# Bulk loads cut into rows of about 2 KB, one field selected by four one-hots in tiles 1 to 3, and new engine orders in a recommendation tower

### What is the reference?

```python
e = jnp.stack([tbl_0[ids[:, 0]], tbl_1[ids[:, 1]], ...], axis=1)      # 512 x 50 x 16
gram = jnp.einsum('bid,bjd->bij', e, e)
z = gram[:, _I_IDX, _J_IDX]                                           # 512 x 1225
h = jnp.concatenate([z, dense_ctx], axis=1)                           # 512 x 1241
h = jnp.maximum(h @ W_top1 + b_top1, 0.0)                             # 512 x 512
h = jnp.maximum(h @ W_top2 + b_top2, 0.0)                             # 512 x 256
y = h @ W_top3
```

### What does the change do?

`FROM` goes from 2 to 1, so one field is selected by four one-hots in tile 1 as well, and one gather of 94 goes away. The small tables and W1 lie in DRAM so that each row of a load is contiguous and short; `wide` is loaded in three parts, W1 in 12 and the 12,500-row table in four, with rows of at most 2,560 bytes. The 12,500-row table is loaded before the wait for tile 1's one-hots and not behind it. The quotients are stored between the second and the third part of the small tables. Each engine's order is written anew.

```diff
--- before.py
+++ after.py
@@ -22,7 +22,7 @@
 BIG = 4
 PARTS = 4
 BR = 25
-FROM = 2
+FROM = 1
 SMALL = [f for f in range(F) if ROWS[f] <= R * P]
 LARGE = [BIG] + [f for f in range(F) if ROWS[f] > R * P and f != BIG]
 SLOTS = SMALL + LARGE
@@ -245,29 +245,42 @@
             sp.dma_start(ids_sb[:, NL:], ids[:, NL:]).then_inc(ids_loaded, 16)
             sp.dma_start(consts[:], consts_in).then_inc(consts_loaded, 16)
 
-            for n, (a, b) in enumerate(TABLE_PARTS):
-                sp.dma_start(table[:, a:b, :], small.rearrange("p (s c) -> p s c", s=NS)[:, a:b, :]
+            def load_table(n):
+
+                a, b = TABLE_PARTS[n]
+                sp.dma_start(table[:, a:b, :], small.rearrange("(s p) c -> p s c", p=P)[:, a:b, :]
                              ).then_inc(tables_loaded[n], 16)
 
+            def load_wide(t):
+
+                for a, b in wide_groups(t):
+                    sp.dma_start(wide[:, t % 2, P * a:P * b], quotients[t:t + 1, P * a:P * b].to_broadcast([P, P * (b - a)])
+                                 ).then_inc(wide_loaded[t], 16)
+
+            load_table(0)
+            load_table(1)
             sp.wait_ge(quot_ready, 1)
             by_field = quotients.rearrange("t (s b) -> s t b", s=NQ)
             sp.dma_start(by_field[0:NS], quot_t[0:NS, :].rearrange("s (t b) -> s t b", t=TILES)).then_inc(quot_stored, 16)
+            load_table(2)
+            load_table(3)
             sp.wait_ge(big_ready, 1)
             sp.dma_start(by_field[NS:NQ, FROM:], quot_t[W:W + PARTS, P * FROM:].rearrange("s (t b) -> s t b", b=P)
                          ).then_inc(quot_stored, 16)
             sp.wait_ge(quot_stored, 32)
-            sp.dma_start(wide[:, 1, 0:NS * P], quotients[1:2, 0:NS * P].to_broadcast([P, NS * P])
-                         ).then_inc(wide_loaded[1], 16)
-            sp.dma_start(wide[:, 0, :], quotients[2:3].to_broadcast([P, NQ * P])).then_inc(wide_loaded[2], 16)
-            sp.dma_start(w1_sb[:], w1.rearrange("p (c n) -> p c n", c=CH)).then_inc(w1_loaded, 16)
+            load_wide(1)
+            load_wide(2)
+            for c in range(CH):
+                sp.dma_start(w1_sb[:, c], w1.rearrange("(c p) n -> p c n", p=P)[:, c]).then_inc(w1_loaded, 16)
             for side in range(2):
                 sp.dma_start(z[SIDE * side + WIDE:SIDE * (side + 1)], extra[side:side + 1, 0:2]).then_inc(extra_loaded[0], 16)
             sp.dma_start(w2_sb[:], w2.rearrange("(k p) n -> p k n", p=P)).then_inc(w2_loaded, 16)
             sp.dma_start(b2_sb[:], b2).then_inc(w2_loaded, 16)
             sp.dma_start(w3_sb[:], w3.to_broadcast([P, H2])).then_inc(w2_loaded, 16)
+            for i in range(PARTS):
+                sp.dma_start(table_big[:, i], big.rearrange("(i p r) d -> p i (r d)", i=PARTS, r=BR)[:, i]).then_inc(big_loaded, 16)
             sp.wait_ge(onehot_ready, NBC + NWC)
-            sp.dma_start(wide[:, 1, :], quotients[3:4].to_broadcast([P, NQ * P])).then_inc(wide_loaded[3], 16)
-            sp.dma_start(table_big[:], big.rearrange("(i p r) d -> p i (r d)", i=PARTS, r=BR)).then_inc(big_loaded, 16)
+            load_wide(3)
             for t in range(2, TILES):
                 sp.wait_ge(sums_made, t - 1)
                 for side in range(2):
@@ -332,7 +345,7 @@
                 a, b = wide_groups(t)[u]
                 n = NWC * (t - 1) + u
                 if u == 0:
-                    act.wait_ge(wide_loaded[t], 16)
+                    act.wait_ge(wide_loaded[t], 16 * NWC)
                     if t >= 2:
                         act.wait_ge(rows_made, first_unit(t - 1))
                 nc.scalar.activation(onehot[:, t % 2, a:b, :],
@@ -426,52 +439,52 @@
 
             onehots_first()
             onehots(1, 0)
+            onehots(1, 1)
+            shift(0)
+            place_lower(0)
+            onehots(1, 2)
+            raise_mid(0)
+            spread_mid(0)
             clear(blocks[:, 1]).then_inc(zeroed[1], 1)
-            place_lower(0)
-            shift(0)
-            onehots(1, 1)
...
@@ -657,95 +670,99 @@
             fold(0, 0)
             pick(0, 1)
             fold(0, 1)
-            picks(0, 2, 4)
-            folds(0, 2, 4)
-            picks(0, 4, 6)
+            pick(0, 2)
+            fold(0, 2)
+            pick(0, 3)
+            fold(0, 3)
+            pick(0, 4)
             fold(0, 4)
+            pick(0, 5)
+            fold(0, 5)
             pick(0, 6)
-            folds(0, 5, 7)
+            fold(0, 6)
...
@@ -790,7 +807,7 @@
                 m = first_unit(t) + NSC
                 pe.wait_ge(rows_used, m - 1)
                 pe.wait_ge(onehot_ready, NBC + NWC * t)
-                pe.wait_ge(big_loaded, 16)
+                pe.wait_ge(big_loaded, 16 * PARTS)
                 for i in range(PARTS):
                     ins = nc.tensor.matmul(psm[:, m % 2, 0:BR * D], onehot[:, t % 2, NS + i, :], table_big[:, i, :],
                                            start=(i == 0), stop=(i == PARTS - 1))
@@ -841,7 +858,7 @@
                 for n in range(2):
                     pe.wait_ge(y_copied[n], 2 * (t + 1))
                 if t == 0:
-                    pe.wait_ge(w1_loaded, 16)
+                    pe.wait_ge(w1_loaded, 16 * CH)
                 else:
                     pe.wait_ge(h1t_ready, t)
                 if t != 1:
@@ -921,51 +938,59 @@
             broadcast(4)
             select(0, 3)
             broadcast(5)
-            selections(0, 4, 6)
+            select(0, 4)
             broadcast(6)
-            selections(0, 6, NSC)
-            selections(1, 0, 4)
+            selections(0, 5, NSC)
+            selections(1, 0, 5)
             product_y(0)
-            selections(1, 4, 8)
-            product_x(0, 0, YS)
-            select(1, 8)
+            selections(1, 5, 7)
             layer0 = first_layer(0)
             chunks(layer0, 2)
-            selections(2, 0, 2)
+            select(1, 7)
             chunks(layer0, 1)
+            select(1, 8)
+            select_big(1)
+            select(2, 0)
+            chunks(layer0, 1)
+            select(2, 1)
+            product_x(0, 0, YS)
             select(2, 2)
+            chunks(layer0, 2)
+            select(2, 3)
+            chunks(layer0, 2)
+            select(2, 4)
             chunks(layer0, 1)
-            select(2, 3)
...
@@ -1026,9 +1051,9 @@
         "ids_t": ids[:, :, columns].transpose(2, 1, 0).reshape(W + PARTS, B),
 
         "extra": dense.reshape(2, CH, TILES, P).transpose(0, 2, 1, 3).reshape(2, TILES * CH * P),
-        "small": np.stack(packed, 1).reshape(P, NS * R * D),
+        "small": np.concatenate(packed, 0),
         "big": big.reshape(PARTS * P * BR, D),
-        "w1": w1[weight_rows()].reshape(P, CH * H1),
+        "w1": w1[weight_rows().T.reshape(-1)],
         "w2": a["W_top2"],
         "b2": a["b_top2"][None],
         "w3": a["W_top3"].reshape(1, H2),
```

More of the change, by code:

```diff
@@ L428, in _ @@
             onehots(1, 0)
-            clear(blocks[:, 1]).then_inc(zeroed[1], 1)
-            place_lower(0)
-            shift(0)
-            onehots(1, 1)
-            spread_mid(0)
-            raise_mid(0)
-            onehots(1, 2)
+            onehots(1, 1)
[4 more added lines that the diff above has]
+            spread_mid(0)
+            clear(blocks[:, 1]).then_inc(zeroed[1], 1)
+            unload_y(0)
+            spread_late(0, 0, YS)
             onehots(2, 0)
-            unload_y(0)
+            onehots(2, 1)
             raise_late(0, 0, YS)
-            spread_late(0, 0, YS)
-            onehots(2, 1)
+            unload_x(0, 0, CH)
             place_lower(1)
-            unload_x(0, 0, CH)
-            raise_mid(1)
-            spread_mid(1)
             shift(1)
             onehots(2, 2)
+            hidden(0)
+            spread_mid(1)
+            raise_mid(1)
             onehots(3, 0)
-            hidden(0)
+            onehots(3, 1)
             unload_y(1)
@@ L451, in _ @@
             raise_late(1, 0, YS)
-            place_lower(2)
             unload_x(1, 0, CH)
             shift(2)
-            onehots(3, 1)
+            place_lower(2)
+            onehots(3, 2)
+            raise_mid(2)
             spread_mid(2)
-            raise_mid(2)
-            onehots(3, 2)
+            hidden(1)
             unload_y(2)
-            hidden(1)
+            raise_late(2, 0, YS)
             spread_late(2, 0, YS)
+            unload_x(2, 0, CH)
             place_lower(3)
             shift(3)
-            raise_late(2, 0, YS)
-            unload_x(2, 0, CH)
+            raise_mid(3)
             spread_mid(3)
-            raise_mid(3)
             hidden(2)
             unload_y(3)
+            raise_late(3, 0, CUT)
             spread_late(3, 0, CUT)
-            raise_late(3, 0, CUT)
             unload_x(3, 0, CH - TAIL)
+            spread_late(3, CUT, YS)
             raise_late(3, CUT, YS)
-            spread_late(3, CUT, YS)
             unload_x(3, CH - TAIL, CH)
@@ L659, in _ @@
             fold(0, 1)
```

(128 more changed lines are left out.)

### Where does the old version spend its time?

The page is one execution under the profiler, slowest core; times in us unless marked ns, Lnnn a source line. Parts: engine busy times, 40 slices in busy tenths (PEclk is TensorE's granted clock), DMA queues, the critical chain, the costliest instruction groups (busy, mean ns, idle before and its releaser), DMA issues.

```text
span 235.9 us, 3098 instructions
## 1 busy us (share of the span) xinstructions
PE 125.1 (53%) x1253; PEld 112.4 (48%) x1253; DVE 91.6 (39%) x159; ACT 70.3 (30%) x101; POOL 90.1 (38%) x98
## 2 busy tenths in 40 slices
PE   0862303002003030030041299999999999999995
PEld 0751202001002020020031298999799988898994
DVE  7532101003001020000280388978886975655411
ACT  7642003600000050000092072493568025133210
POOL 4777777777777777777740000000000000000000
PEclk9996555555555555555555569999999999999999
DMA  5779700000000000000008000000000000000000
GB/s 160 259 275 431 274 6 7 8 7 6 7 7 6 7 7 7 6 10 7 6 5 306 1 0 3 4 0 5 0 3 0 0 5 1 3 3 0 3 3 0
DMA packets 6141, 10.88 MB, mean 46 GB/s; under 512 B 2148, under 2 KB 5189, under 8 KB 5997
## 3 DMA queue, kind: packets, MB, share of 16 engines
q1 hardware_dynamic: 3119, 9.91, 11.5%
q0 software_dynamic: 3008, 0.78, 3.6%
HBM read 10.65 MB, written 0.03 MB: 45 GB/s over the span
## 4 chain that ended last, share of the span: by engine, by line
PE 47%; another core or an unknown queue 33%; issue 13%; DVE 3%; ACT 2%; DMA 1%; SPq 0%; DVEq 0%
PE p L836 15%; PE psm L784 12%; PE gram L810 5%; PE gram L829 4%; PE pt L901 3%; PE psm L836 2%; PE psm L795 2%; PE gram L836 1%; DVE fixed L532 1%; PE pt L890 1%; DMA ids_t_sb<-in_ids_t 1%; PE pt L766 1%; DVE picked L543 1%; ACT blocks L211 1%
## 5 line engine op out<-in xcount | busy, mean ns | idle before, releaser
L784 PE MATMUL psm<-table,onehot 128*128 128x160 f32 x208 | 43.9, 364 | 88.7 <-issue 54.3
L784 PEld LDWEIGHTS psm<-table,onehot 128*128 128x128 f32 x208 | 37.4, 235 | 92.2 <-issue 55.9
L543 DVE TENSOR_TENSOR picked<-psm,mask 128x480 f32<-128x480 f32 (+1 forms) x36 | 22.8, 636 | 115.8 <-remote 86.8
L293 POOL DMA_INDIRECT moving<-tbl,ids_sb x48 | 45.5, 948 | 14.6 <-issue 14.6
L288 POOL DMA_INDIRECT moving<-tbl,ids_sb x46 | 44.4, 965 | 16.1 <-issue 13.7
L836 PE MATMUL p<-z,w_sb 128*128 128x128 f32 x312 | 39.0, 276 | 0.0
L836 PEld LDWEIGHTS p<-z,w_sb 128*128 128x128 f32 x312 | 37.1, 192 | 0.7 <-issue 0.7
L211 ACT COPY blocks<-mcols 32x384 f32<-32x384 f32 (+3 forms) x15 | 13.0, 865 | 41.6 <-DVE mcols L592 36.6
L532 DVE TENSOR_REDUCE fixed<-picked 128x48 f32<-128x480 f32 (+1 forms) x36 | 21.7, 622 | 0.2
L226 ACT COPY z<-gram 63x384 f32<-63x384 f32 (+1 forms) x18 | 7.8, 436 | 38.6 <-PE gram L810 23.7
L810 PE MATMUL gram<-blocks,scols 128*63 128x48 f32 x256 | 11.1, 242 | 12.8 <-issue 12.8
(11 more groups left out here) (57 smaller groups left out, 90.8 us busy)
## 6 DMA issues: line engine op xcount, KB each, us to landing
w_sb<-in_w SPq DMA_DIRECT2D x1, 3072.0 KB
wide<-quotients SPq DMA_DIRECT2D x2, 960.0 KB
moving<-tbl,ids_sb POOLq DMA_INDIRECT x94
wide<-quotients SPq DMA_DIRECT2D x1, 832.0 KB
table_big<-in_big SPq DMA_DIRECT2D x1, 800.0 KB
table<-in_small SPq DMA_DIRECT2D x1, 720.0 KB
table<-in_small SPq DMA_DIRECT2D x1, 640.0 KB
w_sb<-in_w SPq DMA_DIRECT2D x1, 512.0 KB
```

What stands on the lines that cost most here:

```text
L293: nc.gpsimd.indirect_dma_start(moving[:, t, XS + n, 0:D], None, tables[HALF + n], bass.IndirectOffsetOnAxis(ap=large_ids[:, t, HALF + n:HA ...
L543: nc.vector.tensor_tensor(picked[:, m % 3, 0:k], psm[:, m % 2, 0:k * R * D].rearrange("p (f r d) -> p f d r", r=R, d=D), mask[:, t, a:b, : ...
L784: ins = nc.tensor.matmul(psm[:, m % 2, (f - a) * R * D:(f - a + 1) * R * D], onehot[:, t % 2, f, :], table[:, f, :], start=True, stop=True)
```

### How long did it take before?

| | |
|---|---|
| time, median of 3 runs | 238.37 us (237.24 to 238.44) |
| the profiled execution's own time | 237.84 us |
| its span | 235.9 us |
| busy: PE, PEld, DVE, ACT, POOL | 125.1, 112.4, 91.6, 70.3, 90.1 us |
| mean granted clock of TensorE | 0.747 |
| indirect gathers | 94 |

### What did the forecast say?

With the stall gone, indirect gathers bound the kernel: the last landing about 121.5 us, plus 14.7 us behind it, is 136; 2 us between span and time and 5 us for imperfect orders give 143 us, range 137 to 243.

### Faster or slower?

Run time went up by 3.0%.

The kernel after takes 244.83 us (median of 10 runs, 244.06 to 246.36) against 238.05 us for the kernel before in the same comparison: 1.0298 times as long, 95% interval 1.0269 to 1.0326. It is slower by 6.8 us. The profiled execution took 244.2 us with a span of 242.4 us. Every ratio in this document leaves out the executions over 1.5% above the fastest of their kernel, and every list of runs has them all: in one later set the kernel before gave 237.8 to 245.5 us.

The account below looks back on a forecast made before the run.

Parts of the forecast that it names:

- TensorE stalls from about 14 to 135 us and is full behind that: TensorE's whole span: start-up fine until 14 us, almost nothing finished until 135 us, then 30.00 of 30.00 us busy.
- The stall comes from how large rows of bulk loads meet the matmuls: TensorE's stall during wide and w1 loads: rows of 2.5 KB or less had slightly better than even odds to end it.
- Without the stall the pace of the gathers bounds the kernel: GpSimd's indirect gathers, one each 1.25 us: the last starts at 118.9 us, lands about 121.5; the kernel takes 143 us.
- The rival: TensorE's stall comes from total load, ends unchanged, and the full stage grows by 2.85 us: 241 us; slower given 0.33.

### Why was the prediction wrong?

The prediction said 143 us, faster, for a kernel that takes 244.8 us against 238.1. Here tile 0's "turn" is VectorE's transpose of its columns, its "first product" is the dot products of the fields gathered first (product_y), and a "pick" is VectorE's reading of one group of selected rows. The main cause of the measured loss is that the stall of TensorE (it finishes one 128x160 matmul in 2.8 us, and one in about 0.3 us behind the stall), which both kernels have until about 131 to 135 us, no longer hides tile 0's turn and first product. In the kernel before, VectorE turned tile 0's mid columns at 117.3 us and the product was over at 137.2 us, 2.3 us behind the stall's end. In the kernel after the turn came at 133.4 us and the product was over at 142.1 us. These 4.9 us are most of the 6.5 us between the two spans, and in nine profiles of kernels with 93 or 94 gathers the time behind that product varies less (97.7 to 100.9 us in eight of them, 102.9 in one) than its end does, from 137.1 to 146.8 us.

- *TensorE stalls from about 14 to 135 us and is full behind that.* Right, and read correctly from the trace: 11.2 us between two picks for four matmuls, at 7 GB/s of DMA, and 30.00 busy us of 30.00 later.
- *The stall comes from how large rows of bulk loads meet the matmuls, so smaller rows have a good chance to end it.* This is the step that failed. It rested on the stall beginning while DMA was busy. With the new loads alone the kernel took 1.0028 times the time of before (0.9993 to 1.0064), and the stall ended at 134.98 us where it had ended at 134.91. With the bulk loads held back until tile 0 was selected, the fourth pick was late still (16.0 us; 17.3 in the kernel before, 13.6 without the gathers) and the time 238.15 us. With the gathers left out and the bulk loads as they were, there was no stall and the kernel took 131.0 us. With 48 gathers for 94 it ended by 70.8 us and the kernel took 185.7. The stall needs GpSimd's indirect gathers, and by these runs the size of the bulk rows has no part in it.
- *Without the stall the pace of the gathers bounds the kernel, so 143 us.* Not tested by this change, since the stall stayed. No run has all the gathers and no stall.
- *The rival: the stall returns and ends at the same time, and the time is 238.4 + 2.85 = 241 us.* The stall did stay (total load is not its reason either, by the run with the loads held back), but the sum is short of the measured time by 3.8 us. It took the work behind the stall as fixed and added one product to it. What it left out is which work is inside. The kernel after reaches tile 1's first pick at 109.7 us, the second at 125.8, and the third at 132.8 only because the stall ends; its new order puts the turn behind the third, the old one behind the second. An estimate from the run of the new loads alone, where tile 1's second pick fell at 123.8 us, 2.0 us ahead of 125.8, and the product was over at 137.5: with the old order this execution would have had its product done at about 137.5 too. The product of FROM = 1 itself is the smaller term: behind tile 0's first product the kernel after takes 1.6 us more than the kernel before. With it taken out again and the new orders kept, the kernel still took 244.4 us, 1.0224 times before.

Loads, FROM = 1 and orders do not add up: loads with FROM = 1 in the old orders cost 3.1%, loads with the new orders at FROM = 2 cost 2.2%, and all three 3.0%; the new orders with the old loads were not run. A cost that is paid once, for missing the end of the stall, would look like this, but no run isolates it. A second way to miss the end is seen in the profiles: where tile 0's third pick came by 13.5 us, the ninth came between 72 and 108 us, and where it came at 15.6 us or later, the ninth came at 125.7 us or later and the product at 143.8 or later, in either order. That includes an execution whose instructions up to that pick are those of the kernel before, and the kernel after itself is on both sides: two profiles of it have the ninth pick at 92.9 and 131.2 us. In between lies the profile of the new loads and orders at FROM = 2, with the ninth pick at 107.6 us: tile 1's second and third pick came back to back at 134.9 us, so there the order cost some 0.6 us, and the product ended at 143.1 all the same. A selection takes 1 to 2 us ahead of the stall and 16.8 us in it, so what is not done at the start is paid for many times over. This fits the wide spread of single runs, but for the runs without a profile it was not shown.

Not settled: that the order alone costs the kernel after its 4.9 us. With the turn moved ahead of tile 1's second pick the kernel after ran in 241.75 us once, below all its other runs (244.06 and more, none taken beside it), but three more runs took 248.8 to 251.2. Putting the late order into the kernel before gave a ratio of 1.0155 with an interval from 0.9978 to 1.0332. Nor is it settled why no run with FROM = 1 in the old orders came below 245.4 us. Why no run of the kernel after came below 244.06 us, while most of the kernel before lie near 238, is open with that. Nor is it known what the gathers do to TensorE. Their instructions and transfers need not be under way for it: from 66 to 69 us in the run with 48 gathers, and from 124 to 131 us in the kernel after, GpSimd was idle and DMA moved nothing, and TensorE was still slow. What outlasts the gathers was not found.

The Trainium skill, in "SBUF — State Buffer", section "Who interferes with whom", states that "DMA never contends with a compute engine", and that the one contention is a port pair shared by VectorE and GpSimd. The traces agree as to transfers: inside the stall of the kernel before, TensorE was let one 48-column matmul through each 2.1 us with DMA at a share of 0.98 (126 to 128 us) and at 0.00 (130 to 132 us) alike, and with the gathers left out it worked without a gap from 30 us on. So the hold that the gathers have on TensorE is not to be taken for a contest of this kind.

### What carries over to other kernels?

When an engine goes slow, ask what else runs through the whole slow stretch and stops near its end, and not only what was busy at its start: here GpSimd's row ran to 121 us while the first bulk loads were over at 30. Leaving out one suspect, with its signals kept, tells in one run whether it is needed. Then look past the suspect's own end: here, in the kernel after, the slow stretch went on to about 131 us, with GpSimd idle from 119.6 and DMA from 121. A stretch that ends at a time set by another engine is a container: count what each engine's fixed order puts inside it, for an order that moves one short dependent chain past its end can pay for the whole chain, however little work was added. And where a microsecond at the start is multiplied like this, compare many runs, or pair each time with its profile, ahead of believing an order to be better.

### What did the runs show of the hardware?

- TensorE, while GpSimd issued 64-byte-row gathers one each 1.25 us, completed one 128x160 fp32 matmul per 2.8 us, as read from picks 16.8 us apart for six in all nine profiles of the table, and 11.2 us for four in five of them. At the same granted clock of 0.50 (1.2 GHz) right behind the stall of the run with 48 gathers, two picks that waited for TensorE stood 1.60 us apart for six, so the clock does not explain it.
- The pace does not follow a matmul's width: in the kernel before, matmuls of 48 columns were let through mostly one each 2.1 us, against 2.8 us for 160. The distances read inside the stall are multiples of 0.70 us: 1.40, 2.10, 2.80 and 3.51 us between single matmuls (kernel before, and the run with the bulk loads held back), 11.2, 16.1 and 16.8 us between picks. No run tells why.
- TensorE stayed slow with GpSimd idle and DMA at a share of 0.00: from 66 to 69 us in the run with 48 gathers, from 124 to 131 us in the kernel after. (At the pace behind the stall a selection takes 1.6 us, and the ones under way came at 70.8 and 132.8 us.)
- The slow stretch begins some 10 us after the first gather (at about 13 us; the first starts at 2.87 us) and outlasts the last one by 13.8 us after 94 and at most 7.3 us after 48.
- The records of TensorE show a selection started and over within 2 us where VectorE sees its result up to 36 us later (the one at 35.53 us is picked at 71.92 us). Ends of matmuls are modelled; when a result is there is read from the engine that waits for it.
